# Feed-forward: last chunk's norm ahead of the first activation, next layer's first tile projected between the up projections

## What was changed

It moves three things. First, the fourth chunk's deviations go ahead of the first up projection, its squares, Ln and Exp ahead of the first Gelu, and its affine behind step 0's Gelu. Second, `gate`, `hh` and `fin` get other places in the arena, so that `sq2`, `ra` and `rb` are free in the feed-forward. Third, with that, the next layer's first tile is gathered (`first_two`) at step 5 instead of step 10, projected into banks 2 and 3 behind the eighth up projection, rotated by VectorE in steps 8 and 9, squared by ScalarE at step 9, and its norms and the scaling of q are finished behind step 11. Layer 1 then begins with the turn of that tile. GpSimd's program is unchanged.

```diff
@@ -270,9 +270,9 @@
         oT = carve(5 * NE + INNER, INNER // P, TILE)
 
 
-        gate = carve(0, 3, CH)
-        hh = carve(3 * CH, 3, CH)
-        fin = carve(4 * NE, 2, CH)
+        gate = carve(3 * NE, 3, CH)
+        hh = carve(3 * NE + 3 * CH, 3, CH)
+        fin = carve(0, 2, CH)
 
         def turns(eng, base, ahead, step):
 
@@ -787,15 +787,16 @@
 
             for l in range(LAYERS):
                 base = NT * l
-                act.wait_ge(*((za_done, START + NC * l) if l else (aff_ready, START + 5 * NC)))
-
-                def squares(t):
+                if l == 0:
+                    act.wait_ge(aff_ready, START + 5 * NC)
+
+                def squares(t, b=4):
 
                     act.wait_ge(qk2_ps, t + (START + 1))
                     act.wait_ge(sssum_ready, t + START)
-                    A.activation(sq2[:, INNER:2 * INNER], bank(5), ACT.Square).then_inc(sqk_ready, 1)
+                    A.activation(sq2[:, INNER:2 * INNER], bank(b + 1), ACT.Square).then_inc(sqk_ready, 1)
                     act.wait_ge(rot0_ready, t + (START + 1))
-                    A.activation(sq2[:, 0:INNER], bank(4), ACT.Square).then_inc(sq2_ready, 1)
+                    A.activation(sq2[:, 0:INNER], bank(b), ACT.Square).then_inc(sq2_ready, 1)
 
                 def copy_v(t, u):
                     act.wait_ge(v2_ps, t + (START + 1))
@@ -833,10 +834,14 @@
                     act.wait_ge(pv_ps, t + (START + 1))
                     A.copy(oT[:, :, :], bank(6).rearrange("p (a b) -> p a b", a=INNER // P)).then_inc(oT_ready, 1)
 
-                squares(base)
+                if l == 0:
+                    squares(base)
                 shifted(base + 2, 0, 2 * TILE)
-                inv_norms(base)
+                if l == 0:
+                    inv_norms(base)
                 copy_kT(base, 0)
+                if l:
+                    act.wait_ge(za_done, START + NC * l)
                 squares(base + 1)
                 shifted(base + 3, 1, 3 * TILE)
                 exps(base, 0)
@@ -879,7 +884,9 @@
                 squares_of((n5 + 2,))
                 scaled_ht(1)
                 inv_stds((n5 + 2,))
+                squares_of((n5 + 3,))
                 scaled_ht(2)
+                inv_stds((n5 + 3,))
 
                 def rows_out(c):
                     act.wait_ge(finT_ps, START + c + 1)
@@ -890,19 +897,19 @@
                     k, b, m = 3 * NC * l + i, i % 3, HB[i % 3][1]
                     if l == LAYERS - 1 and b == 2 and i > 6:
                         rows_out(i // 3 - 2)
-                    if l < LAYERS - 1 and i == 3 * NC - 2:
+                    if l < LAYERS - 1 and i == 5:
                         first_two(l + 1, (za_done, START + NC * l + 1))
+                    if l < LAYERS - 1 and i == 9:
+                        squares(base + NT, 2)
                     act.wait_ge(up_ps, START + k + 1)
                     act.wait_ge(hh_ready, START + k - 2)
                     A.activation(gate[0:m, b, :], PS[0:m, (7 - i % 2) * CH:(8 - i % 2) * CH], ACT.Gelu,
                                  bias=b1_s[0:m, l, 3 + b:4 + b]).then_inc(gate_ready, 1)
                     if i == 0:
-                        squares_of((n5 + 3,))
-                    if i == 2:
-                        inv_stds((n5 + 3,))
                         scaled_ht(3)
                 if l < LAYERS - 1:
                     exp_and_ln()
+                    inv_norms(base + NT)
                 else:
                     rows_out(NC - 2)
                     rows_out(NC - 1)
@@ -1140,12 +1147,12 @@
             for l in range(LAYERS):
                 base = NT * l
 
-                def project_qk(t, u):
+                def project_qk(t, u, layer=l, b=4):
                     pe.wait_ge(hs_ready, t + (START + 1))
                     pe.wait_ge(sq2_ready, t + START)
-                    mm(bank(4), hc[:, u, :], wqkv_s[:, l, 0:INNER]).then_inc(q2_ps, 1)
+                    mm(bank(b), hc[:, u, :], wqkv_s[:, layer, 0:INNER]).then_inc(q2_ps, 1)
                     pe.wait_ge(rot1_ready, t + START)
-                    mm(bank(5), hc[:, u, :], wqkv_s[:, l, INNER:2 * INNER]).then_inc(qk2_ps, 1)
+                    mm(bank(b + 1), hc[:, u, :], wqkv_s[:, layer, INNER:2 * INNER]).then_inc(qk2_ps, 1)
 
                 def project_v(t, u):
                     pe.wait_ge(hv_ready, t + (START + 1))
@@ -1223,11 +1230,14 @@
                         ins = mm(bank(6, TILE), wo_s[:, l, g, :], oT[:, g, :], g == 0, g == INNER // P - 1)
                     ins.then_inc(wo_ps, 1)
 
-                project_qk(base, 0)
                 if l:
+                    turn_qk(base)
                     pe.wait_ge(za_done, START + NC * l)
-                project_qk(base + 1, 1)
-                turn_qk(base)
+                    project_qk(base + 1, 1)
+                else:
+                    project_qk(base, 0)
+                    project_qk(base + 1, 1)
+                    turn_qk(base)
                 masks(base, mask0_bf)
                 scores(base, 0)
                 project_v(base, 0)
@@ -1299,12 +1309,13 @@
                                                   fin[:, c % 2, j * TILE:(j + 1) * TILE], ident[:, :])
                     ins.then_inc(finT_ps, 1)
 
+                deviations_of_z(3)
                 for i in range(3 * NC):
                     up(i)
                     if i == 0:
-                        deviations_of_z(3)
-                    if i == 1:
                         mean_squares(5 + l, (3,))
+                    if l < LAYERS - 1 and i == 7:
+                        project_qk(base + NT, 0, l + 1, 2)
                     if i % 3 == 0 and i:
                         down(i // 3 - 1)
                     if l == LAYERS - 1 and i % 3 == 1 and i > 6:
@@ -1573,12 +1584,12 @@
             for l in range(LAYERS):
                 base = NT * l
                 dve.wait_ge(rot_ready, START + l + 1)
-                q4 = PS[:, 4 * CH:6 * CH].rearrange("p (j h d) -> p j h d", j=2, h=H)
                 a4 = ra[:, :].rearrange("p (j h d) -> p j h d", j=2, h=H)
                 b4 = rb[:, :].rearrange("p (j h d) -> p j h d", j=2, h=H)
                 hd = DH // 2
 
-                def rotate(t, nt, halves=(0, 1)):
+                def rotate(t, nt, halves=(0, 1), b=4):
+                    q4 = PS[:, b * CH:(b + 2) * CH].rearrange("p (j h d) -> p j h d", j=2, h=H)
                     if 0 in halves:
                         dve.wait_ge(q2_ps, t + (START + 1))
                         dve.wait_ge(qT_ps, t + START)
@@ -1644,11 +1655,12 @@
                     dve.wait_ge(wo_ps, t + (START + 1))
                     V.tensor_tensor(cols_at(ZB, off + 1, TILE), bank(6, TILE), cols_at(ZA, off + 1, TILE), ALU.add).then_inc(zb_done, 1)
 
-                rotate(base, 0)
-                add_parts(base)
-                sum_squares(base)
-                guard_squares(base)
-                scale_q(base)
+                if l == 0:
+                    rotate(base, 0)
+                    add_parts(base)
+                    sum_squares(base)
+                    guard_squares(base)
+                    scale_q(base)
                 copy_qT(base)
                 rotate(base + 1, 1, (0,))
                 maxima(base, 0)
@@ -1692,7 +1704,7 @@
                 turns(dve, base, 2, attend)
 
 
-                normed(5 + l, (1, 2))
+                normed(5 + l, (1, 2, 3))
 
                 def add_down(c):
                     dve.wait_ge(down_ps, START + NC * l + c + 1)
@@ -1715,10 +1727,18 @@
                     V.scalar_tensor_tensor(out=hh[0:m, b, :], in0=PS[0:m, (4 + i % 2) * CH:(5 + i % 2) * CH],
                                            scalar=b1_s[0:m, l, b:b + 1], in1=gate[0:m, b, :],
                                            op0=ALU.add, op1=ALU.mult).then_inc(hh_ready, 1)
-                    if i == 2:
-                        normed(5 + l, (3,))
                     if b == 0 and i:
                         add_down(i // 3 - 1)
+                    if l < LAYERS - 1 and i == 8:
+                        dve.wait_ge(rot_ready, START + l + 2)
+                        rotate(base + NT, 0, (0,), 2)
+                    if l < LAYERS - 1 and i == 9:
+                        rotate(base + NT, 0, (1,), 2)
+                        add_parts(base + NT)
+                if l < LAYERS - 1:
+                    sum_squares(base + NT)
+                    guard_squares(base + NT)
+                    scale_q(base + NT)
                 add_down(NC - 1)
```

## The computation

```python
def _layer(x, wqkv, qs, ksc, wo, lg, lb, w1, b1, w2, b2):
    h = shift_token(x)                 # half of the features come from the token before
    qkv = h @ wqkv                     # 128 -> 3 * 512, 8 heads of 64
    q, k, v = to_heads(qkv)
    q = l2norm(q) * qs
    k = l2norm(k) * ksc
    q, k = rotary_xpos(q, k)
    o = local_attention(q, k, v)       # windows of 64 tokens, each sees its own and the one before
    x = x + o @ wo
    h = shift_token(x)
    h = (h - mean(h)) / sqrt(var(h) + 1e-05) * lg + lb
    h = h @ w1 + b1                    # 128 -> 2 * 341
    a, g = split(h, 2)
    h = a * gelu(g)
    return x + h @ w2 + b2

for l in range(2):
    x = _layer(x, ...)
```

## The kernel as it stood

| what | value |
|---|---|
| time, median of 3 runs (lowest to highest) | 995.97 us (993.62 to 997.11) |
| profiled execution: own time / span | 998.5 us / 996.7 us |
| busy: TensorE, VectorE, ScalarE, GpSimd | 83%, 76%, 60%, 49% |
| chain that ended last, by engine | PE 37%, DVE 25%, ACT 20%, issue 14% |
| 706 to 726 us (feed-forward of layer 0, first part): PE, ACT, DVE busy; granted clock | 16.48, 15.28, 4.99 us; 0.99 |
| 726 to 752 us (its rest): PE, ACT, DVE busy; granted clock | 23.97, 7.75, 8.80 us; 0.88 |
| 752 to 775 us (turn to layer 1): PE, ACT, DVE busy; granted clock | 14.68, 9.49, 16.76 us; 0.81 |
| 949 to 968 us (feed-forward of layer 1, first part): PE, ACT, DVE busy; granted clock | 15.38, 12.03, 6.46 us; 0.91 |

### Profiler output for the unedited kernel

One profiled execution on the slowest core, in us unless ns is written; L12 is line 12 of the kernel. 1 busy time (PEld: TensorE's weight loads), 2 busy tenths in 40 slices (PEclk: granted clock), 3 DMA queues, 4 the chain that ended last, 5 costly groups with the idle time before them and its releaser, 6 DMA issues.

```text
span 996.7 us, 17642 instructions
## 1 busy us (share of the span) xinstructions
PE 822.9 (83%) x5004; PEld 530.4 (53%) x5004; DVE 755.4 (76%) x2830; ACT 600.3 (60%) x1515; POOL 486.2 (49%) x375
## 2 busy tenths in 40 slices
PE   5667778787787877767868999998986999999987
PEld 3524455555554545446625666666433766666633
DVE  1938899999999999722258999998236899999523
ACT  3665545455554555426576788777634777877652
POOL 4003677767777776853024555553034455555100
PEclk9677999999999999987998999999988999999989
DMA  6600000000000000000000000000000000000001
GB/s 216 186 0 0 1 2 1 0 1 0 0 0 0 0 0 0 1 1 0 1 0 1 1 0 0 0 0 1 0 1 0 2 0 0 0 0 1 1 1 42
DMA packets 17692, 11.55 MB, mean 12 GB/s; under 512 B 6083, under 2 KB 16749, under 8 KB 17517
## 3 DMA queue, kind: packets, MB, share of 16 engines
q1 hardware_dynamic: 15932, 11.02, 3.5%
q10 hardware_dynamic: 1712, 0.01, 0.1%
HBM read 9.98 MB, written 1.05 MB: 11 GB/s over the span
## 4 chain that ended last, share of the span: by engine, by line
PE 37%; DVE 25%; ACT 20%; issue 14%; POOL 1%; DVEq 1%; DMA 1%; SPq 0%; ACTq 0%; POOLq 0%
PE PS L915 26%; DVE arena L1497 12%; ACT arena L821 8%; PE PS L1195 4%; ACT arena L684 4%; PE PS L919 4%; DVE nmx L1623 3%; DVE arena L1591 2%; PE PS L1162 2%; DVE cand L1479 2%; ACT arena L834 1%; ACT rstd L577 1%; DVE PS L1483 1%; ACT rstd L580 1%; DVE arena L1593 1%
## 5 line engine op out<-in xcount | busy, mean ns | idle before, releaser
L684 ACT COPY arena<-PS 128x512 f32<-128x512 f32 x256 | 131.8, 599 | 143.3 <-PE PS L915 143.3
L438 POOL TENSOR_TENSOR arena<-arena 128x1024 f32<-128x1024 f32 x64 | 151.0, 2359 | 113.1 <-DVE arena L1497 113.1
L915 PE MATMUL PS<-ZA,ZB 64*128 64x512 f32 x512 | 132.9, 635 | 80.1 <-DVE arena L1497 54.6
L1497 DVE SCALAR_TENSOR_TENSOR arena<-PS,thr,arena 128x1024 f32<-128x1024 f32 x128 | 158.5, 1279 | 26.5 <-ACT arena L684 23.7
L821 ACT ACTIVATE arena<-PS,nmx 128x192 f32<-128x192 f32 x256 | 103.7, 431 | 35.0 <-DVE nmx L1623 35.0
L915 PEld LDWEIGHTS PS<-ZA,ZB 64*128 64x128 f32 x512 | 51.1, 192 | 121.4 <-issue 121.4
L495 POOL TENSOR_TENSOR arena<-arena 128x512 f32<-128x512 f32 x64 | 64.6, 1010 | 100.2 <-ACT arena L798 97.4
L501 POOL TENSOR_TENSOR arena<-arena,rr 128x512 f32<-128x512 f32 x32 | 52.4, 1638 | 87.7 <-ACT rr L811 87.7
L438 POOL TENSOR_TENSOR rotL<-arena 128x1024 f32<-128x1024 f32 x32 | 75.4, 2357 | 2.8
L915 PE MATMUL PS<-wqkv_s,hc 128*128 128x512 f32 (+1 forms) x160 | 67.7, 536 | 8.5 <-ACT arena L798 3.2
L1640 DVE TENSOR_SCALAR arena<-arena,rinv 128x192 f32<-128x192 f32 x256 | 68.0, 329 | 1.1
(11 more groups left out here) (205 smaller groups left out, 1938.8 us busy)
## 6 DMA issues: line engine op xcount, KB each, us to landing
rot_s<-in_rotary SPq DMA_DIRECT2D x1, 2048.0 KB
wqkv_s<-in_L_ffn_wqkv SPq DMA_DIRECT2D x1, 1536.0 KB
x_tok<-in_L_attn_x SPq DMA_DIRECT2D x4, 256.0 KB, 4.3
rotL<-in_L_ffn_wq SPq DMA_DIRECT2D x1, 1024.0 KB, 7.6
out<-x_tok SPq DMA_DIRECT2D x4, 256.0 KB, 2.3
wmod_s<-in_L_wmod SPq DMA_DIRECT2D x2, 384.0 KB, 5.5
w_s<-in_L_ffn_w SPq DMA_DIRECT2D x1, 682.0 KB
arena<-in_L_ffn_expert_down SPq DMA_DIRECT2D x1, 512.0 KB, 9.4
```

What stands on the lines that cost most here:

```text
L438: nc.gpsimd.tensor_tensor(out, a, b, ALU.add).then_inc(added_ready, 1)
L684: A.copy(head_s[2 * p + j][:, n * CH:(n + 1) * CH], bank(2 * j + n)).then_inc(pair_ready, 1)
L915: return nc.tensor.matmul(o, w, m, start=start, stop=stop)
L1497: V.scalar_tensor_tensor(out=head_s[h], in0=PS[:, 2 * j * CH:2 * (j + 1) * CH], scalar=thr[:, u, h:h + 1], in1=head_s[h], op0=ALU.is_ge, o ...
```

## Measured

Change in run time: -0.99%.

The changed kernel takes 986.11 us (median of 4 runs, 983.64 to 986.88) against 995.66 us (4 runs, 993.62 to 997.11): a ratio of 0.9901, 95% interval 0.9876 to 0.9926. It is 9.5 us faster. The profiled execution took 986.2 us by its own time and spans 984.4 us.

The account below looks back on a forecast made before the run. TensorE was taken to bound the feed-forward, with two holes: the fourth chunk's norm and the turn of the layer. 995.97 - 4.2 (norm) - 4.7 (turn) = 987.1 us, range 982 to 992.5, chance 0.87 for faster.

Parts of the forecast that it names:

- the norm's new place: Feed-forward, fourth chunk's norm ahead of the first Gelu: 0.6 to 3.6 us, 2.1 on average, per layer; 4.2 us.
- the layers' turn: From layer 0 to layer 1, first tile prepared early: 5.6 - 1.9 + 1.0 = 4.7 us less.
- the norm's waits: Each feed-forward: sixth up projection starts at an estimated 725.8 instead of 726.43, 0.6 us gained per layer.
- the slow stretch: Eight matmuls behind the sixth up projection's wait: 2.96 us goes if the new wait keeps the clock, chance one half.
- turn and scores at the higher clock: Layer 1's start: turn and scores (1.93 and 3.05 us) run about 1 us faster.
- the feed-forward's growth: Layer 0's feed-forward: TensorE carries 1.88 us more, plus 0.6 us of stalls by extra VectorE and ScalarE work.
- The first tile would be turned right behind the last down projection: Turn of the layer: first tile turned at about 753.8 instead of 759.41, 5.6 us earlier.
- The second tile's projection would come between: Turn of the layer: the second tile's projection, 1.88 us, stands between turn and scores.
- The forecast's half: Feed-forward: chance of one half that the new wait of about 2.4 us does not lower the clock.
- The strongest way to the other side: Both layers: clock stays low over twice as many matmuls (3 us each), Gelu stalls cancel the turn's gain; about 1000 us.

## Review

### Why the prediction was right

The forecast was 987.1 us, as 4.2 us from the norm's new place and 4.7 us from the layers' turn. Measured were 986.11 us against 995.66, and 986.54 against 996.18 in a second set. Direction, total and the two mechanisms were right. Three terms were too small (the norm's waits 1.2 us against 1.9, the slow stretch 3.0 against 4.1, turn and scores at the higher clock 1.0 against 1.9), one slightly too large (the feed-forward's growth, 2.5 against 2.2), and one of 0.6 us was missing. They do not cancel: in the profiled executions the terms come to 11.4 us, 2.5 more than the 8.9 forecast. The profiled execution of the kernel before took 998.5 us, 2.8 above its median, and that of the changed kernel 986.2, its median; what the other executions did in these stages is not known. That the median lies only 1.0 us from the forecast is therefore in part luck. The main cause of the gain has two parts.

**The turn of the layer.** Before, TensorE finished the feed-forward of layer 0, projected the next layer's first tile, and then waited for its rotation, squares, sums, norms and scaling on VectorE, ScalarE and GpSimd: 15.88 us from the start of the last down projection to the end of the first scores. With the tile prepared between the up projections it is 7.85 us. That part alone, with the fourth chunk's norm left in its old place, made the kernel 0.9904 of the time before (988.28 us against 998.09). The forecast's terms, one by one:

- The feed-forward would grow by the projection and some stalls, 2.5 us. Measured: 1.74 us for the projection, from the start of the second down projection to that of the last (17.42 us instead of 15.68), and one stall of 0.46 us just ahead of that second one, where ScalarE makes six copies between two Gelus: 2.2 us in all. Neither part alone has this stall.
- The first tile would be turned right behind the last down projection. It was: TensorE turned it at 750.24, 2.65 us after that projection's start, instead of 10.90 us. VectorE had scaled q by 749.31 and GpSimd k by 750.21, which is just in time.
- The second tile's projection would come between, 1.9 us. Measured 1.95 us.
- About 1 us from a higher clock. This term was too small: turn and scores took 0.88 and 2.20 us instead of 1.93 and 3.05, 1.9 us less, at a granted clock of 1.00 instead of 0.56 and 0.72. TensorE no longer idles ahead of them, where it had waited 3.05 us. Over the whole turn the granted clock went from 0.89 to 1.00.
- Not forecast: the masks and scores of the second tile ran slower than before, 3.24 us instead of 2.64, at a granted clock of 0.68 instead of 0.85. The rest of that attention so gave 0.58 and 0.50 us back in the two profiles of the change. It is no fixed price of the change: with two idle matmuls in the changed kernel's wait of 2.67 us these masks and scores took 2.63 us, at 0.86, and the rest of the attention 181.73 us instead of 182.47.

The net is 8.03 - 2.20 - 0.58 = 5.3 us in the profile, against 4.7 forecast.

**The norm ahead of the first Gelu.** The fourth chunk's Ln and Exp no longer break into the run of Gelus. That removes three table loads per layer and a wait of TensorE of 3.10 us ahead of the sixth up projection, and puts one of 2.67 us ahead of the third. How much of this is the loads and how much the moved Ln and Exp was not separated. The norm's part alone made the kernel 0.9903 of the time before (987.94 us against 998.09), and in its profile the eight matmuls behind the wait took 3.64 us in both layers. The forecast gave 0.6 us per layer for the waits and up to 2.96 us for the slow stretch behind them, with a chance of one half. The waits gave 0.96 us (0.53 + 3.10 against 2.67). The first term was too small: it came from an estimate of when the sixth up projection would start, 0.6 us earlier than before. Counted from the last residual of the attention, it started about 1.2 us earlier with the norm's part alone; the waits before and after could have been subtracted. The slow stretch is the larger term, and it is real. The granted clock in the wait, in the matmuls behind it, and after them, in the kernel before:

```profile
722.30:726.40 4.10, 1.03 (x3) 0.19 (x2) 1.15 (x3) 3.36 (x4) 3.64 (x1) 0.89 0.00 0
726.40:732.80 6.40, 6.37 (x8) 2.40 (x9) 1.95 (x3) 0.68 (x1) 5.19 (x1) 0.54 0.00 0
732.80:748.50 15.70, 14.11 (x33) 5.50 (x32) 5.82 (x8) 6.64 (x13) 0.00 (x0) 1.00 0.01 2
```

In layer 0 of the changed kernel, the wait of 2.67 us and the matmuls behind it:

```profile
713.80:716.40 2.60, 0.01 (x1) 0.00 (x0) 1.15 (x2) 2.59 (x4) 2.02 (x1) 1.00 0.00 0
716.40:721.60 5.20, 5.13 (x8) 2.05 (x9) 1.50 (x2) 1.04 (x2) 5.20 (x1) 0.67 0.00 0
```

And in layer 1:

```profile
945.30:947.90 2.60, 0.02 (x1) 0.00 (x0) 1.17 (x2) 2.59 (x4) 0.00 (x0) 1.00 0.00 0
947.90:952.00 4.10, 4.01 (x9) 1.59 (x10) 1.50 (x2) 1.39 (x3) 0.00 (x0) 1.00 0.00 0
```

The columns are the stretch, its length, the busy time of PE, PEld, DVE, ACT and POOL, and then the granted clock. Before, the matmuls behind the wait ran at 0.54, close to the lower of the two levels (1.2 of 2.4 GHz). In the changed kernel those of layer 0 ran at 0.67 and those of layer 1 at 1.00, behind waits of the same 2.67 us. So the change got the whole 2.9 us back in layer 1 and 1.2 us (6.56 - 5.33) in layer 0, together 4.1 of the 5.9 us. The forecast's half, 3.0 us, was a mean over two outcomes, full fall or none; the measured case in layer 0 is a third, a fall of part length.

That the slow stretch comes from TensorE's idling, and not from the table loads, was shown by keeping TensorE busy. With three idle matmuls in the old wait and every table load in its place, the unchanged kernel took 990.04 us against 998.09, ratio 0.9941, and layer 0's eight matmuls took 3.64 instead of 6.56 us, at a granted clock of 1.00; layer 1's, in two groups of four, took 1.92 and 1.96 us. With two idle matmuls in the new wait of the changed kernel, layer 0's eight took 3.64 instead of 5.33 us, in one profile.

The clock gate is described in the Trainium skill, page "TensorE: Matmul & The Clock Gate", Part 1: the array's clock is halved or passed whole by how busy TensorE has lately been, and its activity window runs freely, so that the place of the transition varies. The first half agrees with the filled waits: 0.54 behind the empty wait of 3.10 us, 1.00 behind the filled one. The second would explain why one wait of 2.67 us brings a fall and another does not, and why the matmuls behind the wait of 3.10 us took 5.08 and 5.20 us in one kernel and 6.56 in another; against pure chance stands that both profiles of the changed kernel show 5.33 us in layer 0 and full speed in layer 1. That is open.

**The sum.** From layer 0's last residual to layer 1's last down projection the profile of before took 281.03 us and that of the changed kernel 269.61. Of these 11.4 us, 4.1 are matmuls at a higher clock behind the norm's waits, 1.8 are shorter waits and work in the norm's part, and 5.5 the turn, the last two as the profile of each part alone gave them. The medians show 9.5 us, with an interval from 7.4 to 12.3. They do not show the split: each part alone had a gain of about 10 us by its median (10.2 the norm, 9.8 the turn), against a kernel before that was 2 us slower in that set. Whether the two parts together make the clock fall in layer 0, where the norm alone did not, stays open. With the new buffer places alone, without the early projection, the kernel took 996.95 us against 996.18, 1.0005 (0.9983 to 1.0026): they allow the early projection and bring nothing themselves.

The strongest way to the other side, a clock that falls in the new wait and stays low for twice as many matmuls, with stalls among the Gelus, did not come. The fall behind the new wait lasted at most the eight matmuls of layer 0, and the one new stall was 0.46 us.

### What to carry to other kernels

Where one engine bounds a stage and another chain follows that needs several engines in turn, run that chain's first item inside the bounded stage: it cost 2.2 us of the busy engine's time and took 8 us off the turn. A wait of TensorE of about 3 us must be priced with the matmuls behind it, which here cost 1.5 to 3.0 us more behind 3.10 us, and nothing or 1.7 us behind 2.67 us; a run that fills the wait with idle matmuls tells how much. Gains read from one profile each need not add (7.6 and 8.3 us alone, 11.4 together), since the same code behind the same wait ran slow for different lengths; here they did once the slow matmuls were taken off (1.8 and 5.5, together 7.3).

### What the runs showed of the hardware

- The same code behind the same wait ran at different speeds: behind 3.10 us eight matmuls took 6.56 us in both layers of the kernel with the new places, and 5.08 and 5.20 us in the one with the turn's part; behind 2.67 us 5.33 us or 3.63 to 3.64.
- Idle matmuls can pay for themselves: three of them in each layer (2.74 us of TensorE's time each time) made the kernel before faster, ratio 0.9941 (0.9914 to 0.9969).
- An Exp that followed an Ln had a table load of its own in the middle of the Gelus (717.93 and 719.93, 1.28 us each), and none where the shared table had been loaded ahead. The Trainium skill, page "ScalarE: Activation LUTs", section "Table sets: the hidden batching unit", has Ln and Exp share one set and one load; that was so in this kernel only behind the explicit preload.
